# Expert results summed in DRAM, two raw weight buffers, one packed table word a tile

**Profiler page.** The page is one execution under the profiler, slowest core; times in us unless marked ns, Lnnn a source line. Parts: engine busy times, 40 slices in busy tenths (PEclk is TensorE's granted clock), DMA queues, the critical chain, the costliest instruction groups (busy, mean ns, idle before and its releaser), DMA issues.

```text
span 1896.1 us, 32638 instructions
## 1 busy us (share of the span) xinstructions
PE 1685.9 (89%) x10036; PEld 1429.8 (75%) x10037; DVE 1001.3 (53%) x1854; ACT 762.7 (40%) x1604; POOL 348.3 (18%) x418
## 2 busy tenths in 40 slices
PE   7998999799989999999478975999799889999982
PEld 6998877588868888887466754888688778888871
DVE  4333666754454444455566566343554645455665
ACT  4230566542243324353255654444432234244451
POOL 0030100000402222231221005000000523344330
PEclk9999999899999999999689996999999999999995
DMA  5100000300344416355200031000500025455656
GB/s 203 45 0 0 1 2 1 122 24 0 101 155 156 158 32 253 114 213 192 101 1 1 1 125 54 1 1 1 227 1 1 1 65 189 144 175 179 207 199 228
DMA packets 75496, 174.14 MB, mean 92 GB/s; under 512 B 16368, under 2 KB 22672, under 8 KB 69776
## 3 DMA queue, kind: packets, MB, share of 16 engines
q1 hardware_dynamic: 64144, 141.45, 21.1%
q0 software_dynamic: 11264, 31.53, 4.9%
HBM read 150.87 MB, written 22.08 MB: 91 GB/s over the span
## 4 chain that ended last, share of the span: by engine, by line
PE 74%; DVE 15%; ACT 4%; DMA 3%; issue 2%; POOL 1%; SPq 0%; DVEq 0%; POOLq 0%; ACTq 0%
PE PS L618 23%; PE PS L970 18%; PE PS L990 10%; PE PS L932 9%; PE PS L686 6%; PE PS L622 4%; DVE mx L1494 2%; DVE R L1432 2%; DVE SC L1505 1%; ACT SC L1121 1%; PE PS L656 1%; PE PS L786 1%; DVE SC L1589 1%; PE PS L752 1%; DVE XL L1596 1%
## 5 line engine op out<-in xcount | busy, mean ns | idle before, releaser
L970 PE MATMUL PS<-WE,XE 128*128 128x512 f32 (+1 forms) x1944 | 398.3, 363 | 8.4 <-DVE WE L1784 7.3
L970 PEld LDWEIGHTS PS<-WE,XE 128*128 128x128 f32 x1944 | 340.9, 190 | 50.0 <-issue 8.9
L618 PE MATMUL PS<-XH,GU 128*128 128x512 f32 x864 | 280.3, 393 | 15.5 <-DVE XL L1596 9.6
L622 PE MATMUL PS<-CST,SC 128*128 128x128 f32 (+2 forms) x1149 | 174.2, 289 | 80.9 <-DVE SC L1468 26.7
L990 PE MATMUL PS<-WE,XE 128*128 128x512 f32 (+1 forms) x855 | 214.7, 403 | 13.9 <-DVE WE L1784 7.1
L622 PEld LDWEIGHTS PS<-CST,SC 128*128 128x128 f32 (+2 forms) x1149 | 140.2, 147 | 114.9 <-issue 32.3
L1784 DVE TENSOR_TENSOR WE<-WC,WE 128x704 fp32r<-128x704 f32 (+2 forms) x144 | 191.5, 1370 | 65.5 <-ACT WE L1247 42.2
L932 PE MATMUL PS<-DN,HID 128*128 128x512 f32 x840 | 202.5, 390 | 3.4 <-DVE HID L1768 3.2
L618 PEld LDWEIGHTS PS<-XH,GU 128*128 128x128 f32 x864 | 163.7, 190 | 51.4 <-DVE XL L1596 9.9
L990 PEld LDWEIGHTS PS<-WE,XE 128*128 128x128 f32 (+1 forms) x855 | 158.6, 191 | 47.4 <-issue 7.9
L932 PEld LDWEIGHTS PS<-DN,HID 128*128 128x128 f32 x840 | 157.4, 188 | 37.5 <-DVE HID L1768 5.0
(11 more groups left out here) (239 smaller groups left out, 2416.6 us busy)
## 6 DMA issues: line engine op xcount, KB each, us to landing
WC<-in_e_gu SPq DMA_DIRECT2D x16, 2048.0 KB, 8.6
WC<-in_e_gu SPq DMA_DIRECT2D x32, 704.0 KB, 4.4
WC<-in_e_d SPq DMA_DIRECT2D x16, 1024.0 KB, 7.3
WC<-in_e_d SPq DMA_DIRECT2D x16, 512.0 KB, 4.1
WAB<-ytok SPq DMA_DIRECT2D x8, 1024.0 KB, 12.9
WAB<-in_s_w SPq DMA_DIRECT2D x1, 5632.0 KB, 16.2
WAB<-in_base_gu SPq DMA_DIRECT2D x4, 1024.0 KB, 7.4
xrows<-SC SPq DMA_DIRECT2D x16, 256.0 KB, 2.7
```

What stands on the lines that cost most here:

```text
L618: last = nc.tensor.matmul(out, lhsT, rhs, start=n == 0, stop=n == len(pairs) - 1)
L622: return nc.tensor.transpose(out, src, ident if ident_ is None else ident_)
L970: last = nc.tensor.matmul(PS[:, 2 * blk + part, 0:bw], lhsT, rhs, start=k == 0 and m == 0, stop=k == KC - 1 and m == 2)
```

**Timings so far.**

- Time, median of 3 runs: 1897.63 us (1896.91 to 1899.65)
- The profiled execution: its own time: 1897.96 us
- Its span in the profile: 1896.1 us, granted clock 0.952
- TensorE matmul busy: 1685.9 us, 89% of the span
- VectorE busy: 1001.3 us, 53%
- ScalarE busy: 762.7 us, 40%
- GpSimd busy: 348.3 us, 18%
- DMA: 174.14 MB, mean 92 GB/s
- Chain that ended last: PE 74%, DVE 15%, ACT 4%, DMA 3%, issue 2%, POOL 1%

**Task.**

```python
def moe(x, gate_w, w_gate_up, w_down, K):    # layer 2: E=8, K=2, I=1024; layer 3: E=16, K=4, I=352
    probs = softmax(x @ gate_w)
    w, idx = top_k(probs, K)                 # layer 2 divides w by its sum
    comb = zeros(n, E).at[arange(n)[:, None], idx].set(w)
    out = 0
    for e in range(E):
        y = (silu(x @ w1[e]) * (x @ w3[e])) @ w2[e]
        out = out + comb[:, e:e + 1] * y
    return out
t = t + attention2(norm(t))
t = t + moe2(norm(t)) + base(norm(t))
t = t + attention3(norm(t))                  # layer norms and a gelu block inside
t = t + moe3(norm(t)) + shared(norm(t))
```

**Modification.**

- `ytok` is replaced by `total`, with one row for each token (and spare rows for empty slots). `R` is copied into it once the dense block is done, and each tile's scatter adds to the rows in DRAM (`compute_op=ALU.add`). A store waits until the store before it has landed, and the stores wait until the copy of `R` has.
- The share of a slot is scattered with its token number (`choice` and `slot_dst` have two words a row), and VectorE multiplies by it where it copied the tile's result out of PSUM. `combine` and `wk` are gone; `load_back` reads `total` into `R`.
- Layer 3 has two raw weight buffers, chosen by the expert's parity; they lie in `WAB` and no longer in `WC`.
- The expert's ordinal, whether the tile is its first, whether the next tile is, and the earlier tile's ordinal are packed into one word of a table; an engine loads one word a tile instead of two or three.
- `gather(i + 4)` is issued ahead of `store(i)`, and in the loop it waits for one more transpose.

```diff
         e_in = {2: [chunks(WC[:, 0:4096], 2), chunks(WC[:, 4096:8192], 2), chunks(WC[:, 4096:8192], 8)],
-                3: [chunks(WC[:, 4608:6016], 2), chunks(WC[:, 6016:7424], 2), chunks(WC[:, 0:1536], 3)]}
+                3: [WAB[:, HALF:HALF + 8704].rearrange("p (u n) -> p u n", u=2)[:, :, at:at + n * w].rearrange("p u (k n) -> p u k n", k=n)
+                    for at, n, w in ((0, 2, 2 * I3), (2 * 2 * I3, 2, 2 * I3), (4 * 2 * I3, 3, D))]}
+
+        def raw(l, part, o):
+
+            return e_in[2][part] if l == 2 else e_in[3][part][:, bass.ds(o & 1, 1)].rearrange("p u k n -> p (u k) n")
...
+        slot_rows = H[:, 3420:3420 + 2 * N_IOTA].rearrange("p (i o) -> p i o", o=2)
+        slots, slot_share = slot_rows[:, :, 0].bitcast(I32), slot_rows[:, :, 1]
...
-        slot_dst = {l: nc.dram_tensor(f"slot_dst{l}", [n * P, 1], I32, kind="Internal").ap() for l, n in ((2, NT2), (3, NT3))}
-        ytok = {l: nc.dram_tensor(f"ytok{l}", [k * T + n * P, D], F32, kind="Internal").ap() for l, k, n in ((2, K2, NT2), (3, K3, NT3))}
+        slot_dst = {l: nc.dram_tensor(f"slot_dst{l}", [n * P, 2], I32, kind="Internal").ap() for l, n in ((2, NT2), (3, NT3))}
+        total = {l: nc.dram_tensor(f"total{l}", [T + n * P, D], F32, kind="Internal").ap() for l, n in ((2, NT2), (3, NT3))}
...
+
+
+            packed = table(eng, word, i, 128 * EXP[l]["e"] - 1)
+            return packed & 31, (packed >> 5) & 1, (packed >> 6) & 1, packed >> 7
 
...
                         for h in range(2):
-                            sp.wait_ge(s[f"lo{h}"], HEAD + 2 * o)
+                            if l == 3:
+                                sp.wait_ge(s[f"wg{h}"], HEAD + 16 * o)
+                                sp.sem_inc(tick, 1)
+                            sp.wait_ge(s[f"lo{h}"], HEAD + 2 * o - (2 if l == 3 else 0))
                             if h and l == 2:
                                 sp.wait_ge(s["dl"], HEAD + 2 * o)
                             sp.sem_inc(tick, 1)
-                            sp.dma_start(e_in[l][h], a[f"e_gu{l}"][bass.ds(e * D + h * D // 2, D // 2), :].rearrange("(k p) n -> p k n", p=P)
+                            sp.dma_start(raw(l, h, o), a[f"e_gu{l}"][bass.ds(e * D + h * D // 2, D // 2), :].rearrange("(k p) n -> p k n", p=P)
                                          ).then_inc(s[f"wg{h}"], 16)
                         if l == 2:
                             sp.wait_ge(s["lo1"], HEAD + 2 * o + 2)
                         else:
-                            sp.wait_ge(s["dl"], HEAD + 2 * o)
+                            sp.wait_ge(s["wd"], HEAD + 32 * o)
+                            sp.sem_inc(tick, 1)
+                            sp.wait_ge(s["dl"], HEAD + 2 * o - 2)
                         sp.sem_inc(tick, 1)
                         for w, c, to in x["pieces"]:
-                            sp.dma_start(e_in[l][2][0:w, c:to, :], a[f"e_d{l}"][bass.ds(e * rows + c * P, (to - c) * w), :]
+                            sp.dma_start(raw(l, 2, o)[0:w, c:to, :], a[f"e_d{l}"][bass.ds(e * rows + c * P, (to - c) * w), :]
                                          .rearrange("(k p) n -> p k n", p=w)).then_inc(s["wd"], 16)
...
             def load_back(l):
 
-                k = EXP[l]["k"]
                 for u in range(2):
                     sp.wait_ge(exp_[l][f"ys{u}"], table(sp, stores, u, 8 * NT3 + 32, 16))
                     sp.sem_inc(tick, 1)
-                src = ytok[l][0:k * T, :].rearrange("(k n) c -> n k c", k=k)
                 for t in range(NT):
-
-                    sp.dma_start(yk[l][:, t], src[t * P:t * P + P, :, :]).then_inc(cmb[f"y{t // 2}"], 16)
+                    sp.dma_start(R[:, t, :], total[l][t * P:t * P + P, :]).then_inc(cmb[f"y{t // 2}"], 16)
...
                         nc.gpsimd.indirect_dma_start(out=slot_dst[l], out_offset=bass.IndirectOffsetOnAxis(ap=posi[:, t, j:j + 1], axis=0),
-                                                     in_=choice[:, j, t:t + 1], in_offset=None).then_inc(s["scat"], 16)
+                                                     in_=choice[:, j, t, :], in_offset=None).then_inc(s["scat"], 16)
...
             def gather(l, i, u, nt):
 
                 with pool.If(nt > i):
-                    pool.wait_ge(exp_[l]["tx"], HEAD + max(i - 1, 0) if isinstance(i, int) else i)
+                    pool.wait_ge(exp_[l]["tx"], HEAD + (max(i - 1, 0) if isinstance(i, int) else i - 1))
...
                     pool.sem_inc(tick, 1)
                     own(nc.gpsimd.tensor_copy(gidx[:, 2 + u:3 + u], slots[:, bass.ds(i, 1)]))
-                    nc.gpsimd.indirect_dma_start(out=ytok[l], out_offset=bass.IndirectOffsetOnAxis(ap=gidx[:, 2 + u:3 + u], axis=0),
-                                                 in_=ysb[:, u, :], in_offset=None).then_inc(exp_[l][f"ys{u}"], 16)
+                    pool.wait_ge(exp_[l][f"ys{1 - u}"], (i - u) * 8 + 16 + 16 * u)
+                    pool.sem_inc(tick, 1)
+                    nc.gpsimd.indirect_dma_start(out=total[l], out_offset=bass.IndirectOffsetOnAxis(ap=gidx[:, 2 + u:3 + u], axis=0),
+                                                 in_=ysb[:, u, :], in_offset=None, compute_op=ALU.add).then_inc(exp_[l][f"ys{u}"], 16)
...
                 pool.wait_ge(lnp["st"], HEAD + 16 * NT * (1 + AT[l]))
                 for i in range(4):
                     gather(l, i, i % 2, nt)
+                pool.wait_ge(ffn["ye"], HEAD + NT * (1 + NORM[l]))
+                pool.dma_start(total[l][0:T, :].rearrange("(t p) c -> p t c", p=P), R[:, :, :]).then_inc(based, 16)
+                pool.wait_ge(based, 16 * (1 + AT[l]))
                 with pool.Fori(0, (n - 4) // 2) as j:
                     own.enter(j, 4)
                     for u in range(2):
+                        gather(l, 2 * j + u + 4, u, nt)
                         store(l, 2 * j + u, u, nt)
-                        gather(l, 2 * j + u + 4, u, nt)
                 own.leave((n - 4) // 2)
                 for i in range((n - 4) // 2 * 2, n):
-                    store(l, i, i % 2, nt)
                     if i + 4 < n:
                         gather(l, i + 4, i % 2, nt)
+                    store(l, i, i % 2, nt)
...
                     with pe.If(nt > i):
+                        o, _, after, last_o = expert_of(pe, l, i)
+                        next_o = o + after
                         with pe.If(nt > i + 1):
                             rows_flip(i + 1, 1 - u)
-                        last_o, next_o = table(pe, ordi, i - 1, x["e"] - 1), table(pe, ordi, i + 1, x["e"] - 1)
                         down(i - 1, last_o)
...
             for t in range(NT):
-                pe.wait_ge(cmb["add"], HEAD + t + 1)
+                pe.wait_ge(cmb[f"y{t // 2}"], HEAD + 64)
                 for k in range(KC):
                     last = flip(PS[:, t, P * k:P * k + P], R[:, t, P * k:P * k + P])
                 last.then_inc(fin_t, 1)
...
+                        o, new, after, _ = expert_of(act, l, i)
...
                     dve.wait_ge(lnp["var"], HEAD + 1 + NORM[l])
 
-            def combine(l, img, b, t):
-
-                s, k = cmb, EXP[l]["k"]
-                dve.wait_ge(s[f"y{b}"], HEAD + 32 * (1 + AT[l]))
-                n = 2 * img + t
-                at = R[:, bass.ds(n, 1), :].rearrange("p o n -> p (o n)")
-                for j in range(k):
-                    ins = v.scalar_tensor_tensor(at, yk[l][:, bass.ds(n, 1), j, :].rearrange("p o n -> p (o n)"), wk[:, bass.ds(n, 1), j],
-                                                 at, ALU.mult, ALU.add)
-                    if l == 3 and j == k - 1:
-                        ins.then_inc(s["add"], 1)
-                    else:
-                        own(ins)
...
                 def stats(b, t):
                     if l == 3:
-                        combine(2, b - b0, b - b0, t)
+                        dve.wait_ge(cmb[f"y{b - b0}"], HEAD + 32)
...
+                        own(v.tensor_tensor(share[:, :, 0:K], top8[:, :, 0:K], r8[1].unsqueeze(2).to_broadcast([P, NT, K]), ALU.mult))
                     else:
-                        own(v.tensor_copy(wk[:, :, 0:K], top8[:, :, 0:K]))
+                        own(v.tensor_copy(share[:, :, 0:K], top8[:, :, 0:K]))
...
+                    own(v.memset(ixw[:, 0:1], 0))
+                    own(v.tensor_scalar(ixw[:, 1:n], ordi[:, 0:n - 1], 1, None, ALU.logical_shift_left))
+                    own(v.tensor_tensor(ixw[:, 0:n], ixw[:, 0:n], newi[:, 1:n + 1], ALU.bitwise_or))
...
-                    v.tensor_copy(ysb[:, u, :], PS[:, 7, :]).then_inc(s["ye"], 1)
+                    v.tensor_scalar(ysb[:, u, :], PS[:, 7, :], slot_share[:, bass.ds(i, 1)], None, ALU.mult).then_inc(s["ye"], 1)
...
             experts(3)
-            dve.wait_ge(ffn["ye"], HEAD + 3 * NT)
-            for n in range(NT):
-                combine(3, n // 2, n // 2, n % 2)
```

More of the change, by code:

```diff
@@ L48 @@
 MASKED = -1e30
-HEAD = 2
+HEAD = 4
 E2, K2, I2 = 8, 2, 1024
@@ L138, in build @@
```

(64 more changed lines are left out.)

**Forecast.** It saw VectorE's additions on the path at the end and in layer 3's attention, and late weight transfers in its experts. 1897.6 - 20 - 9 - 10 + 2 = 1860.6, with a margin 1863 us; 8 times in 10 between 1850 and 1882.

**Effect.** Run time went down by 2.2%.

| | before | after |
|---|---|---|
| Time, median | 1898.32 us (4 runs, 1896.91 to 1899.65) | 1856.84 us (4 runs, 1854.56 to 1859.57) |
| Ratio to before | | 0.9779 (95% interval 0.9763 to 0.9795) |
| The profiled execution: time, span | 1897.96, 1896.1 us | 1856.97, 1855.1 us |
| VectorE busy | 1001.3 us | 971.8 us |
| GpSimd busy | 348.3 us | 375.4 us |

What follows compares the result with a forecast made beforehand.

Steps and rivals of the forecast that it cites:

- the main term: Largest term, at the kernel's end: VectorE's 32 additions go and a shorter read back remains, 20 us saved.
- The end, 20 us forecast: After the last expert tile: 24.3 us of additions dropped, 2 MB read instead of 8 MB, TensorE then paces; 20 us saved.
- Layer 3's attention, 9 us forecast: In layer 3's attention: 16 more additions, 12.2 us together and at least partly on its chain, go; 9 us taken.
- Layer 3's experts, 10 us forecast for the second raw buffer: Last layer's experts: slow stretch loses about 14 us, mostly to late-starting weight transfers; a second buffer should return 10.
- The packed word shortens sequencers that mostly wait for TensorE: nothing.: Engine sequencers: the packed table word shortens them, but they mostly wait for TensorE, so no time is gained.
- Cost of the sum, 2 us and a margin of 2.4: Expert stages: copying R to DRAM and scatters that read, add and write cost 2 us; accumulate margin lifts 1860.6 to 1863.
- A landing below 7 us hides entirely: GpSimd's stores, each waiting for the previous landing: an accumulating store landing in under 7 us costs no time.
- The way to the other side: GpSimd's stores: 10 us landings raise some 39 tiles' period from about 7.3 us, +105 us, near 1965 us; slower 0.08.

**Why the prediction was right.**

The prediction was 1863 us, within 1850 to 1882; measured were 1856.8 us against 1898.3, a ratio of 0.9779. Faster was right, and the main term was right in kind. What it said, step by step:

**The main cause.** Two things of about equal weight made the kernel faster. With the second raw buffer, the earlier gather and the packed word put on the kernel before, and no sum in DRAM, the kernel took 1879.0 us (ratio 0.9899): about 19 us. The remaining step to 1856.8 us, about 22 us, is the sum in DRAM, which takes VectorE's weighted additions off the path in layer 3's attention and at the end: with the loop's three parts alone these two pieces took 657.8 and 45.5 us, as in the kernel before (657.5 and 46.5), and in the kernel after 648.6 and 29.5. No kernel had the sum in DRAM alone, so how the two shares divide in the other order is open.

**The end, 20 us forecast.** It was argued that 24.3 us of additions and a read of 8 MB would go, and that eight tiles of transposes and a short read would be left. From the last down product to the end the kernel before took 46.5 us and the kernel after 29.5: 17.0 us. The additions and the read brought 22 us, a little more than was forecast: from the first addition to the end it was 28.8 us, and from the first transpose to the end it is 11.3, with all eight tiles transposed in 6.4 us; the read went from 7.62 to 3.08 us on the chain. The term that was missing is the queue of stores: from the start of the last down product to the last landing it takes 14.0 us where it took 8.9, so 5.1 us are lost. With stores that overwrite in place of adding, the piece took 25.1 us.

**Layer 3's attention, 9 us forecast.** From layer 2's last down product to layer 3's first expert transpose: 657.5 us before, 648.6 after, so 8.9 us. The mechanism holds in part: on the chain of the kernel before stand 12 of the 16 additions, 8.6 us. But layer 2's last adding store lands 15.4 us after the start of the last down product where the plain one took 12.3, and the read back takes 2.97 us on the chain where it took 4.40. These three make 6.9 us; where the other 2 came from is open.

**Layer 3's experts, 10 us forecast for the second raw buffer.** This step failed, though its error is in the sum's favour. The stage fell by 16.4 us (291.0 to 274.6), and the buffer is not its cause alone: put on the kernel before by itself it gave 4.6 us (1891.8 against 1896.5 us measured beside it; stage 288.2). Taken away from the kernel after it cost 14.5 us (1871.3 us). The stretch that the prediction read as mostly waits for weights had other limits beside that one, and they stood in the trace of the kernel before. Its TensorE waits from 1550 to 1850 us (L990 is the down product, L622 the transposes, L1784 the low part of the weights, L1805 VectorE's product):

```profile
PE PS L990 <- DVE WE L1784: 7.1, 3, 4.8
PE PS L622 <- DVE SC L1805: 5.7, 7, 2.9
PE PS L990 <- issue: 4.6, 4, 1.5
```

In the kernel after the three are 3.6 us, 0.7 us and gone; new there are 2.9 us in eight short waits ahead of gate and up products, where 0.3 us stood. With the buffer alone TensorE still idled 6.9 us in six gaps ahead of down products; issuing the gather ahead of the store removed all six (stage 281.8 us, time 1887.7), and the packed word took off the waits ahead of the hidden transposes (6.5 us in that kernel, 0.7 with the word; stage 273.0, time 1879.0). The gains do not add up one by one: the buffer was worth three times as much beside the other two parts. A share of the 16.4 us is no idle time at all: the same 1552 matrix instructions of the stage kept TensorE busy for 269.3 us at a granted clock of 0.98 before and for 264.2 us at 0.99 after.

**"The packed word shortens sequencers that mostly wait for TensorE: nothing."** Wrong. With each engine reading its two or three table entries again, the kernel after took 1861.7 us, 4.9 us slower, with 6.3 us of waits of TensorE for VectorE's product, in eight places. One is at the start of the stage and seven at a change of expert, right behind ScalarE's split of the next expert's gate and up weights. That there is no slack there to hide the reads in, and that it is the reads themselves and not where they stand among the work, is argued and was not measured apart.

**The order of gather and store** was not in the prediction at all, and of the loop's three parts it costs most to undo: with the gather behind the store again the kernel after took 1875.6 us, 18.8 us more. Fifteen row transposes then waited 20.2 us in total for gathered rows. Next to plain stores the order was worth about 4 us. The rest is, as argued, a loss that the new wait between stores would bring, since a gather behind such a store starts late; it was not measured apart from the slower landing.

**Cost of the sum, 2 us and a margin of 2.4.** The measured cost is of that size: with stores that overwrite in place of adding 1850.7 us, so 6.2 us less; with layer 3's stores freed from waiting for each other 1852.5 us, so 4.3 us less (2.7 by the ratios, whose intervals overlap). What the copy of `R` to DRAM costs was not measured apart. "A landing below 7 us hides entirely" holds up to the last tiles only. Tiles come every 6.7 us and adding stores land in 5.0 to 5.6 us at the median, but the next store left only 0.8 to 1.4 us after each landing from 1771 us on. By these rows, as an estimate, the landing that still hides is under 6 us; landings of 9.0, 7.5 and 7.8 us are not made good before the end. The Trainium skill, in "DMA: Bandwidth & Descriptors", section "Rules for kernel authors", says why the stores must wait at all: an accumulating DMA reads its destination and writes it later, and another accumulate that lands in between is lost. No run here shows such a loss, as every kernel kept stores to the same rows in order.

**The way to the other side** was that adding stores land in 10 us and become the period. They landed in about half of that at the median, and the kernel got faster. It was the right thing to fear: from 1771 us on they are the chain.

**What to carry to other kernels.**

When a stage is short of several things at once, a part put on alone shows its own limit only: here the second buffer was worth 4.6 us by itself and 14.5 beside an earlier gather and a packed table word, so try parts both ways, alone on the old kernel and removed from the new one. Where one engine issues both the loads that another waits for and stores that wait for each other, issue the load first; here that was 18.8 us beside adding stores and about 4 beside plain ones. And when an experiment leaves out part of a result that later steers the work, such as routing, count the tiles before the times are compared, or leave it out behind the last place that steers.

**What the runs showed of the hardware.**

- An indirect store of 128 rows of 2 KB that adds to DRAM lands in 5.6 us at the median from 1690 to 1840 us (22 stores, DMA at 184 GB/s) and in 5.0 us from 1532 to 1592 us (three stores, 216 GB/s). The plain one of the kernel before took 3.4 us from 1700 to 1860 us (22 stores, 186 GB/s) and 3.6 us from 1540 to 1600 us (three stores, 154 GB/s). The longest adding one in layer 3 took 9.0 us.
- GpSimd is held longer by it too: 1.60 us busy at the median for the adding store against 1.00 us for the plain one. With the same waits and no adding it is 1.00 us as well.
- Reading table entries into registers between the tiles was not free in layer 3: with two or three a tile in place of one packed word, on three engines, the kernel took 4.9 us more, and layer 3's stage of 39 tiles 6.7 us more in the trace. Up to the end of layer 2's experts no cost shows.
